# Two-layer cross attention on one core: casts of batches 2 and 3 on VectorE, another order of loads, and VectorE's normalise ahead of its statistics

## The chip, the cores and the metric

The kernel runs on one core of a Trainium2 chip. Such a core has five engines with a queue of instructions each, all in order: TensorE (PE, matrix products, with PEld for its weight loads), VectorE (DVE), ScalarE (ACT), GpSimd (POOL) and SyncE (SP), which here only issues DMA transfers. They wait for each other on semaphores. The metric is the device time of one execution in microseconds, the lower the better.

## The reference

Two cross attentions follow each other, over 8 batches. Cut to what matters:

```python
# layer 0: x (8, 256, 128) queries, latent = ctx (8, 512, 64)
q = x @ Wq + bq; k = latent @ Wk + bk; v = latent @ Wv + bv
w = softmax(q @ k.T * scale, axis=1)          # over the queries
y = w @ v + x
x = (y - mean(y)) * rsqrt(var(y) + 1e-6) * gamma + beta
# layer 1: x queries, the same ctx for keys and values
Q = x @ Wq1 + bq1; K = ctx @ Wk1 + bk1; V = ctx @ Wv1 + bv1
out = x + softmax(Q @ K.T * scale, axis=-1) @ V @ Wo1 + bo1
```

## The kernel before

All of it is one program over 8 batches, with each engine's order written out by hand: a loop over `i` on each engine, in which every step works on the batch `i` minus its own offset, so the batches pass through in a pipeline. Products of weights are made first (`W0`, `W1`, `Wvo`, and the small `bg` vectors), so that a batch's queries meet the context directly.

For batch b, layer 0: TensorE makes `G0` from `x` (`mm_g0`, L382); ScalarE rounds it to `g0_hh` (`round_g0`, L611), VectorE writes the rounded remainder to `g0_lq` (`low_g0`, L747), ScalarE copies `g0_hh` to the upper partitions (`repeat_g0`, L663). The scores `S0` are products of high and low parts (`mm_s0`, L411 and L412) in two halves h. VectorE takes maxima (`max0`, L759), ScalarE the exponentials with their sums (`exp0`, L619 and L621), VectorE the reciprocals of the sums (`invert_z0`, L766), POOL multiplies the context by them (`divide_ctx`, L273, tile `ctxz`). TensorE makes `RT` and `Y` (`mm_rT`, L511; `mm_y`, L523), VectorE copies and adds `x` (`copy_rT`, L849; `add_x`, L786), and takes mean and variance (`variance`, L774 and L777). POOL makes the reciprocal of the standard deviation (`invert_std`, L283 to L289). The normalise of tile half 0 is VectorE's (`norm`, L834), that of half 1 ScalarE's (L654); both write `yn`.

Layer 1: TensorE transposes `yn` (`mm_ynT`, L425), makes `G1` (`mm_g1`, L432), which is split like `G0` (L631, `low_g1` L752, `repeat_g1` L853). Then come scores (`mm_s1`, L445 and L446), maxima (L792), exponentials (L639), a transpose of them (`mm_w1T`, L459), the values (`mm_r1T`, L477), the output product (`mm_out`, L535) and the residual sum (`write_out`, L815). The residual is prepared on POOL (`residual1`, L298 and L302) with `bias_bc`, which `add_bias_rows` (L741, L742, VectorE) makes from a product and from `shift_bc`, a sum of two loaded rows (L334, POOL).

The context comes in three forms: `ctxT_sb` as loaded, its rounded upper part in `cT_h1` (`round_cT_h1`, L843, VectorE) and in the upper half of `cT_hl` (`round_cT_hl`, the upper cast: VectorE L839 for batch 0, ScalarE L659 for 1 to 5), and the remainder in the lower half of `cT_hl` (`low_cT`, L264, POOL). For batches 6 and 7 both casts are done by DMAs that POOL issues (L311, L315). `mm_s0(b)` waits for all of them, the last through the counters `cT_r`, `cT_ra`, `cT_r1` and `cT_ready`.

SP issues the loads in a fixed order, grouped by `LOADS` (L60): batches 4 and 5 are one load of each tensor, and so are 6 and 7; "scores" loads are `xT` and `ctxT`, "values" loads `ctx` and `x`.

In its iteration i VectorE runs, in this order: `repeat_g1(i-6)`, `variance(i-4)`, `copy_rT(i-3)`, `norm(i-5)`, `max0(i-1)` of half 0, `invert_z0(i-2)` of half 1, `low_g0(i)`, `max0(i-1)` of half 1, `add_x(i-3)`, `invert_z0(i-1)` of half 0, `low_g1(i-5)`, with layer 1's steps between. POOL runs `divide_ctx(i)` of half 0, `invert_std(i-2)`, `divide_ctx(i)` of half 1, `residual1(i-4)`, `low_cT(i+2)`, and then what stands there for single iterations.

Of the kernel before, what the change touches and what calls it, by code (L numbers as in the profile page):

```python
# [56 lines left out]
EARLY = 6  # L57
FP = 1

LOADS = [(0, 1), (1, 2), (2, 3), (3, 4), (4, 6), (6, 8)]  # L60


def build(nc, xT, xr, ctxT, ctx, packA, packB, wv0, residual, out):
    es = ExitStack()
    with es:
# [150 lines left out]
        @block.sync  # L216
        def _(sp):
            sp.dma_start(pa[:, :], packA).then_inc(pa_in, 16)
            sp.dma_start(xT_sb[:, 0:T], xT[:, 0:T]).then_inc(x_in[0], 16)


            def load_scores(n):
                lo, hi = LOADS[n]
                sp.dma_start(xT_sb[:, lo * T:hi * T], xT[:, lo * T:hi * T]).then_inc(x_in[n], 16)
                sp.dma_start(ctxT_sb[0:L, lo * M:hi * M], ctxT[:, lo * M:hi * M]).then_inc(cT_in[n], 16)

            def load_values(n):
                lo, hi = LOADS[n]
                sp.dma_start(ctx_sb[:, lo:hi], ctx[:, lo:hi]).then_inc(c_in[n], 16)
                sp.dma_start(x_sb[:, lo:hi], xr[:, lo:hi]).then_inc(xr_in[n], 16)  # L230

            load_scores(1)
            load_values(0)
            load_scores(2)
            sp.dma_start(wv0_sb[:, :], wv0).then_inc(small_in, 16)
            load_values(1)
            sp.dma_start(pb[:, :], packB).then_inc(pb_in, 16)
            load_scores(3)
            sp.dma_start(res_sb[:, :, :], residual).then_inc(res_in, 16)
            load_values(2)  # L240
            load_scores(4)
            load_values(3)
            load_scores(5)
            load_values(4)
            load_values(5)
            for b in range(B - 1):
                sp.wait_ge(o_ready, b + 1)
                sp.dma_start(out[b].rearrange("(n p) e -> p n e", p=P), o_sb[:, b % 2]).then_inc(stored[b % 2], 16)
            sp.wait_ge(o_7_ready[1], 1)
            sp.dma_start(out[B - 1, P:T], o_sb[:, 1, 1]).then_inc(stored[1], 16)  # L250
            sp.wait_ge(stored[0], 16 * B // 2)
            sp.wait_ge(stored[1], 16 * B // 2)
            sp.wait_ge(stored_last, 16)

        @block.gpsimd
        def _(pool):
# [52 lines left out]
            def cast_cT_h1(n):  # L309
                lo, hi = LOADS[n]  # L310
                pool.dma_start(cT_h1[0:L, lo:hi], ctxT[:, lo * M:hi * M].rearrange("l (b m) -> l b m", m=M)).then_inc(cT_h1_cast[n], 16)  # L311

            def cast_cT_hl(n):
                lo, hi = LOADS[n]
                pool.dma_start(cT_hl[L:2 * L, lo:hi], ctxT[:, lo * M:hi * M].rearrange("l (b m) -> l b m", m=M)).then_inc(cT_hl_cast[n], 16)  # L315
# [10 lines left out]
            for i in range(-4, B + 5):  # L326
                if_batch(divide_ctx, i, 0)
                if_batch(invert_std, i - 2)
                if_batch(divide_ctx, i, 1)
                if_batch(residual1, i - 4)  # L330
                if_batch(low_cT, i + 2)
                if i == 1:
                    pool.wait_ge(res_in, 16)
                    pool.tensor_tensor(shift_bc[:, :], res_sb[:, 1], res_sb[:, 2], ALU.add).then_inc(shift_bc_ready, 1)  # L334
                if i == 2:
                    cast_cT_h1(5)
                if i == 3:
                    cast_cT_hl(5)

        @block.tensor  # L340
        def _(pe):
# [44 lines left out]
            def mm_s0(b, h):  # L386
                if b >= 1:
                    pe.wait_ge(w0_ready[h], b)
                if b < FP:
                    pe.wait_ge(g0_f_ready, b + 1)  # L390
                    pe.wait_ge(cT_in[load_of(b)], 16)
                    if b == 0:
                        pe.wait_ge(bias_rows, 1)
                    for c in range(2 * h, 2 * h + 2):
                        last = t.matmul(S0[:, c], ctxT_sb[:, b * M + c * P:b * M + (c + 1) * P], g0_f[:, :], start=True, stop=True)
                    last.then_inc(s0_mm[h], 1)
                    return
                pe.wait_ge(g0_ready, b + 1 - FP)
                if b == 1:
                    pe.wait_ge(bias_rows, 2)  # L400
                if b == 3:
                    pe.wait_ge(bias_rows_late, 2)
                pe.wait_ge(cT_ready, b + 1)
                if b < EARLY:
                    pe.wait_ge(cT_ra, b)
                    pe.wait_ge(cT_r1, b + 1)
                else:
                    pe.wait_ge(cT_hl_cast[load_of(b)], 16)
                    pe.wait_ge(cT_h1_cast[load_of(b)], 16)
                for c in range(2 * h, 2 * h + 2):  # L410
                    t.matmul(S0[:, c], cT_hl[:, b, c * P:(c + 1) * P], g0_hh[:, b % 2], start=True, stop=False)  # L411
                    last = t.matmul(S0[:, c], cT_h1[:, b, c * P:(c + 1) * P], g0_lq[:, b % 2], start=False, stop=True)  # L412
                last.then_inc(s0_mm[h], 1)
# [20 lines left out]
            def mm_s1(b, n):  # L434
                pe.wait_ge(g1_ready, b + 1)
                if b == 0:
                    pe.wait_ge(prep_act, 3)
                    pe.wait_ge(prep_dve, ADDED)
                if b < FP:
                    pe.wait_ge(cT_ready, b + 1)  # L440
                    pe.wait_ge(cT_r, b + 1)
                    pe.wait_ge(cT_r1, b + 1)
                if b >= 1:
                    pe.wait_ge(w1_ready[n], b)
                t.matmul(S1[:, n], g1_hh[:, b % 2, n * P:(n + 1) * P], cT_hl[:, b], start=True, stop=False)  # L445
                t.matmul(S1[:, n], g1_lq[:, b % 2, n * P:(n + 1) * P], cT_h1[:, b], start=False, stop=True).then_inc(s1_mm[n], 1)  # L446
# [140 lines left out]
        def _(act):  # L587
# [69 lines left out]
            def round_cT_hl(b):  # L657
                act.wait_ge(cT_in[load_of(b)], 16)
                a.activation(cT_hl[L:2 * L, b], ctxT_sb[0:L, b * M:(b + 1) * M], ACT.Copy).then_inc(cT_ra, 1)  # L659
# [27 lines left out]
            for i in range(-3, B + 4):  # L687
                if_batch(norm, i - 2, 1)
                if i == 2:
                    copy_weights()  # L690
                if_batch(round_g0, i + 3)
                if i == -2:
                    round_cT_hl(1)
                    repeat_g0(1)
                if_batch(copy_r1T, i - 5)
                if_batch(copy_w1T, i - 4)
                if_batch(copy_ynT, i - 2)
                if_batch(exp0, i + 2, 0)
                if_batch(exp1, i - 3, 1)
                if_batch(round_g1, i - 2)  # L700
                if_batch(exp1, i - 3, 0)
                if i + 3 > 1:
                    if_batch(repeat_g0, i + 3)
                if_batch(exp0, i + 2, 1)
                if 2 <= i + 4 < EARLY:
                    round_cT_hl(i + 4)
            copy_r1T_7(1)
            copy_r1T_7(0)
            act.wait_ge(o_7_ready[0], 1)
# [3 lines left out]
        def _(dve):  # L713
# [149 lines left out]

            for i in range(-1, B + 6):
                if_batch(repeat_g1, i - 6)
                if_batch(variance, i - 4)
                if i == 5:
                    scale_bias()
                if_batch(copy_rT, i - 3)
                if_batch(norm, i - 5, 0)  # L870
                if_batch(invert_z1, i - 7)
                if_batch(max0, i - 1, 0)
                if_batch(copy_w1T, i - 7)
                if_batch(invert_z0, i - 2, 1)
                if_batch(max1, i - 6, 1)
                if i < B + 5:
                    if_batch(write_out, i - 8)
                if i > 1:
                    if_batch(low_g0, i)
                if i == 4:  # L880
                    round_cT_h1(5)
                if i == 3:
                    scale_weights()
                if_batch(max1, i - 6, 0)
                if i == B + 5:
                    write_out(5)
                if_batch(max0, i - 1, 1)
                if i == -1:
                    round_cT_hl(0)
                if_batch(add_x, i - 3)  # L890
                if_batch(invert_z0, i - 1, 0)
                if_batch(low_g1, i - 5)
                if i == 5:
                    add_bias_rows()
                if i < 4:
                    if_early(round_cT_h1, i + 1)
                if i == 0:
                    low_g0(1)
# [52 lines left out]
```

## Time and profile before

| | us |
|---|---|
| median of 3 runs | 78.06 (77.3 to 81.17) |
| the profiled execution | 78.09 |
| its span, first to last instruction | 76.2 |
| busy in the span: PE / DVE / ACT / POOL | 70.7 / 60.8 / 55.7 / 43.7 |

The profile is that of one execution. Times in its rows count from the start of the span. A matmul's end is modelled, so a busy TensorE isn't one at its peak; idle time of an engine is put down to what released it last. The duration of an instruction can overlap the next one on the same engine, so the distance of two starts is often a little less than the duration.

### The profile page before, as it was taken

The page shows a single profiled execution, that of the slowest core. Times are in us where ns is not written, and L with a number is a line of the kernel's source. Part 1 is how long each engine was busy: PE and PEld are TensorE (multiplying, and loading weights), DVE is VectorE, ACT ScalarE, POOL GpSimd, SP SyncE. Part 2 cuts the span into 40 slices and gives each one's busy share as a digit, 9 for nine tenths or more (in the row PEclk, how much of TensorE's full clock was granted, in tenths as well). Part 3 has the DMA queues.
Part 4 walks back from the last instruction along what each step waited for, and adds up shares of the span by engine and source line. Part 5 has one row for each costly group of instructions (what it writes and reads, how often), then busy time and mean ns, then how long its engine had stood idle before and what let it go on. Part 6 is the DMA issues. An engine that isn't in the chain of part 4 may idle for free.

```text
span 76.2 us, 1721 instructions
## 1 busy us (share of the span) xinstructions
PE 70.7 (93%) x434; PEld 51.7 (68%) x434; DVE 60.8 (80%) x180; ACT 55.7 (73%) x161; POOL 43.7 (57%) x84
## 2 busy tenths in 40 slices
PE   4999789999989969999999999999999989999970
PEld 3757474978758638688569947856976758486940
DVE  4456868599988899999968995976988988797640
ACT  3316899999999967999995987475278694939420
POOL 5938339386998949967964745652830890510200
DMA  0798889999934040000000020020002020100222
GB/s 11 241 256 243 223 245 311 181 266 182 322 101 131 0 138 4 0 0 0 0 0 9 0 69 0 0 69 4 0 14 63 0 73 0 46 23 0 77 69 69
DMA packets 5943, 6.55 MB, mean 86 GB/s; under 512 B 621, under 2 KB 4526, under 8 KB 5934
## 3 DMA queue, kind: packets, MB, share of 16 engines
q1 hardware_dynamic: 5550, 5.72, 28.5%
q0 software_dynamic: 160, 0.52, 2.3%
q10 hardware_dynamic: 224, 0.20, 0.8%
q8 instruction: 4, 0.07, 0.4%
q14 instruction: 5, 0.04, 0.2%
HBM read 5.39 MB, written 1.05 MB: 85 GB/s over the span
## 4 chain that ended last, share of the span: by engine, by line
PE 66%; ACT 16%; DVE 8%; issue 6%; DVEq 0%; ACTq 0%
PE WT L459 10%; PE WT L511 10%; PE bank L477 8%; PE S L445 5%; PE S L446 5%; PE S L347 4%; PE bank L432 4%; ACT w L621 4%; ACT w L619 4%; PE bank L535 4%; ACT g_hh L611 3%; PE bank L382 3%; PE WT L523 3%; ACT cT_hl L659 3%; DVE nmax L759 3%
## 5 line engine op out<-in xcount | busy, mean ns | idle before, releaser
L511 PE MATMUL WT<-w,ctxz 128*65 128x256 f32 x64 | 15.3, 381 | 0.0
L511 PEld LDWEIGHTS WT<-w,ctxz 128*65 128x65 f32 x64 | 8.4, 137 | 5.2 <-issue 1.2
L759 DVE TENSOR_REDUCE nmax<-S 128x2 f32<-128x512 f32 x16 | 10.9, 682 | 1.0 <-PE S L412 0.8
L273 POOL TENSOR_TENSOR ctxz<-ctx_sb,rz 128x130 f32<-128x130 f32 x16 | 7.2, 449 | 7.4 <-DVE rz L766 7.2
L639 ACT ACTIVATE w<-S,nmax 128x512 f32<-128x512 f32 x16 | 11.0, 687 | 0.2 <-DVE nmax L792 0.2
L792 DVE TENSOR_REDUCE nmax<-S 128x1 f32<-128x512 f32 x16 | 10.8, 677 | 0.2 <-PE S L446 0.2
L264 POOL TENSOR_TENSOR cT_hl<-ctxT_sb,cT_h 64x512 fp32r<-64x512 f32 x8 | 10.1, 1264 | 1.6 <-DVE cT_h L843 1.6
L646 ACT ACTIVATE w1T<-WT 128x512 f32<-128x512 f32 x8 | 4.8, 597 | 8.3 <-PE WT L459 8.3
L302 POOL TENSOR_TENSOR x1b<-x1g,bias_bc 128x256 f32<-128x256 f32 x8 | 5.8, 726 | 7.8 <-DVE o_sb L815 7.5
L459 PE MATMUL WT<-ident,w 128*128 128x128 f32 x64 | 9.7, 276 | 0.0
L411 PE MATMUL S<-g_hh,cT_hl 128*128 128x256 f32 x28 | 8.7, 332 | 1.0 <-ACT w L621 0.7
L459 PEld LDWEIGHTS WT<-ident,w 128*128 128x128 f32 x64 | 7.5, 140 | 3.1 <-issue 1.8
L619 ACT ACTIVATE w<-S,nmax 128x256 f32<-128x256 f32 x16 | 7.5, 471 | 0.5 <-DVE nmax L759 0.2
L445 PE MATMUL S<-cT_hl,g_hh 128*128 128x512 f32 x16 | 7.8, 489 | 0.0
L621 ACT ACTIVATE w<-S,nmax 128x256 f32<-128x256 f32 x16 | 7.5, 470 | 0.0
L412 PE MATMUL S<-g_lq,cT_h 97*128 97x256 f32 x28 | 7.3, 282 | 0.0
L411 PEld LDWEIGHTS S<-g_hh,cT_hl 128*128 128x128 f32 x28 | 5.3, 190 | 2.3 <-ACT w L621 1.9
L477 PE MATMUL bank<-w1T,ctx_sb 128*64 128x256 f32 x48 | 6.5, 391 | 0.3 <-issue 0.3
L446 PE MATMUL S<-cT_h,g_lq 97*128 97x512 f32 x16 | 6.4, 398 | 0.0
L283 POOL TENSOR_SCALAR var_eps<-mv 128x2 f32<-128x2 f32 x8 | 1.6, 197 | 7.9 <-DVE mv L777 7.8
L805 DVE COPY w1T<-WT 128x512 f32<-128x512 f32 x8 | 5.4, 677 | 0.8 <-PE WT L459 0.8
L298 POOL TENSOR_TENSOR x1g<-yn,res_sb 128x256 f32<-128x256 f32 x8 | 5.9, 735 | 0.0
(99 smaller groups left out, 165.0 us busy)
## 6 DMA issues: line engine op xcount, KB each, us to landing
out<-o_sb SPq DMA_DIRECT2D x7, 128.0 KB, 1.8
ctx_sb<-in_ctx SPq DMA_DIRECT2D x4, 130.0 KB, 4.0
ctx_sb<-in_ctx SPq DMA_DIRECT2D x2, 260.0 KB, 8.8
xT_sb<-in_xT SPq DMA_DIRECT2D x4, 128.0 KB, 3.6
x_sb<-in_xr SPq DMA_DIRECT2D x4, 128.0 KB, 4.0
xT_sb<-in_xT SPq DMA_DIRECT2D x2, 256.0 KB, 6.8
ctxT_sb<-in_ctxT SPq DMA_DIRECT2D x2, 256.0 KB, 7.8
x_sb<-in_xr SPq DMA_DIRECT2D x2, 256.0 KB, 8.9
```

The costliest lines, as they stand in the source:

```text
L264: pool.tensor_tensor(cT_hl[0:L, b], ctxT_sb[0:L, b * M:(b + 1) * M], cT_h1[0:L, b].bitcast(F32), ALU.subtract).then_inc(cT_ready, 1)
L411: t.matmul(S0[:, c], cT_hl[:, b, c * P:(c + 1) * P], g0_hh[:, b % 2], start=True, stop=False)
L445: t.matmul(S1[:, n], g1_hh[:, b % 2, n * P:(n + 1) * P], cT_hl[:, b], start=True, stop=False)
L446: t.matmul(S1[:, n], g1_lq[:, b % 2, n * P:(n + 1) * P], cT_h1[:, b], start=False, stop=True).then_inc(s1_mm[n], 1)
L459: last = t.transpose(WT[:, n, c], w1[:, b % 2, n, c * P:(c + 1) * P], ident[:, :])
L477: last = t.matmul((R1T_5 if b == 5 else R1T)[half], ctx_sb[:, b, c, 0:L], w1T[:, b % 2, c], start=(c < 2), stop=(c >= 2))
L511: last = t.matmul(RT, ctxz[:, b % 2, c], w0[:, b % 2, c], start=(c == 0), stop=(c == NM - 1))
L619: a.activation(w0[:, b % 2, 2 * h], S0[:, 2 * h], ACT.Exp, bias=nmax0[:, b % 2, 2 * h:2 * h + 1], accum_out=z0[:, b % 2, 2 * h:2 * h + 1])
L621: a.activation(w0[:, b % 2, 2 * h + 1], S0[:, 2 * h + 1], ACT.Exp, bias=nmax0[:, b % 2, 2 * h + 1:2 * h + 2], accum_out=z0[:, b % 2, 2 * h ...
L639: a.activation(w1[:, b % 2, n], S1[:, n], ACT.Exp, bias=nmax1[:, b % 2, n:n + 1], accum_out=z1[:, b % 2, n:n + 1]).then_inc(w1_ready[n], 1)
L759: v.tensor_reduce(nmax0[:, b % 2, 2 * h:2 * h + 2], S0[:, 2 * h:2 * h + 2], AX.X, ALU.max, negate=True).then_inc(nmax0_ready[h], 1)
L792: v.tensor_reduce(nmax1[:, b % 2, n:n + 1], S1[:, n], AX.X, ALU.max, negate=True).then_inc(nmax1_ready[n], 1)
```

## The change

- The upper casts of batches 2 and 3 go from ScalarE to VectorE, ahead of `max0(1)` and `max0(2)`; ScalarE keeps 1, 4 and 5, that of 5 behind `norm(0, 1)`; `copy_weights` follows an iteration later. The waits of `mm_s0` are counted anew.
- Batches 4 and 5 are loaded apart; SP's order is changed, with `ctx` and `x` as loads of their own.
- `norm` of half 0 stands ahead of `variance` on VectorE from batch 1 on.
- `shift_bc` is made on POOL in iteration 3 in place of 1; `add_bias_rows` stands in VectorE's iteration 5 behind `invert_z0(3, 1)`, ahead of `low_g0(5)`, in place of its end.
- `mm_s1(0, 1)` no longer waits for the bias rows and `Wvo`; `mm_s1(0, 0)` does.

```diff
-LOADS = [(0, 1), (1, 2), (2, 3), (3, 4), (4, 6), (6, 8)]
+LOADS = [(0, 1), (1, 2), (2, 3), (3, 4), (4, 5), (5, 6), (6, 8)]
...
             load_scores(1)
-            load_values(0)
             load_scores(2)
+            load_context(0)
             sp.dma_start(wv0_sb[:, :], wv0).then_inc(small_in, 16)
-            load_values(1)
+            load_scores(3)
+            load_context(1)
+            load_x(0)
             sp.dma_start(pb[:, :], packB).then_inc(pb_in, 16)
-            load_scores(3)
+            load_scores(4)
+            load_context(2)
+            load_x(1)
+            load_scores(5)
             sp.dma_start(res_sb[:, :, :], residual).then_inc(res_in, 16)
...
                 if_batch(low_cT, i + 2)
-                if i == 1:
+                if i == 3:
                     pool.wait_ge(res_in, 16)
                     pool.tensor_tensor(shift_bc[:, :], res_sb[:, 1], res_sb[:, 2], ALU.add).then_inc(shift_bc_ready, 1)
                 if i == 2:
-                    cast_cT_h1(5)
+                    cast_cT_h1(6)
                 if i == 3:
-                    cast_cT_hl(5)
+                    cast_cT_hl(6)
...
+                if b in (2, 3):
+                    pe.wait_ge(cT_r, b)
+                elif b < EARLY:
+                    pe.wait_ge(cT_ra, b if b == 1 else b - 2)
                 if b < EARLY:
-                    pe.wait_ge(cT_ra, b)
                     pe.wait_ge(cT_r1, b + 1)
...
                 if b == 0:
+                    pe.wait_ge(prep_dve, PREPARED)
+                if b == 0 and n == 0:
                     pe.wait_ge(prep_act, 3)
                     pe.wait_ge(prep_dve, ADDED)
...
                 if_batch(norm, i - 2, 1)
                 if i == 2:
+                    round_cT_hl(5)
+                if i == 3:
                     copy_weights()
...
                 if_batch(exp0, i + 2, 1)
-                if 2 <= i + 4 < EARLY:
-                    round_cT_hl(i + 4)
+                if i == 0:
+                    round_cT_hl(4)
...
                 if_batch(repeat_g1, i - 6)
+                if i > 5:
+                    if_batch(norm, i - 5, 0)
                 if_batch(variance, i - 4)
                 if i == 5:
                     scale_bias()
                 if_batch(copy_rT, i - 3)
-                if_batch(norm, i - 5, 0)
+                if i == 5:
+                    norm(0, 0)
                 if_batch(invert_z1, i - 7)
+                if i in (2, 3):
+                    round_cT_hl(i)
                 if_batch(max0, i - 1, 0)
...
                 if_batch(invert_z0, i - 2, 1)
                 if_batch(max1, i - 6, 1)
                 if i < B + 5:
                     if_batch(write_out, i - 8)
+                if i == 5:
+                    add_bias_rows()
                 if i > 1:
                     if_batch(low_g0, i)
...
                 if_batch(low_g1, i - 5)
-                if i == 5:
-                    add_bias_rows()
```

## Rows read from the trace of the kernel before

**Rows 1.** The page's head.
```profile
span 76.2 us, 1721 instructions
```

**Rows 2.** Busy by stretch: us, PE, PEld, DVE, ACT, POOL, clock, DMA share, GB/s.
```profile
10.00:15.00 5.00, 4.67 (x31) 3.48 (x29) 3.43 (x10) 4.85 (x16) 2.70 (x5) 1.00 1.00 253
28.00:29.00 1.00, 0.42 (x3) 0.30 (x3) 1.00 (x3) 0.07 (x1) 0.92 (x3) 1.00 0.10 25
30.00:35.00 5.00, 5.00 (x32) 3.82 (x31) 4.93 (x16) 4.94 (x15) 4.13 (x8) 1.00 0.01 2
```

**Rows 3.** The chain that ended last, around 28 us: start us, us, what.
```profile
28.19 0.34 DVE yn L834
28.54 0.04 issue
28.58 0.44 PE bank L425 x2
```

**Rows 4.** Timeline, TensorE: start us, us, line, operation, count, idle before and releaser.
```profile
5.71 1.06 PE L382 MATMUL bank<-xT_sb,W 128*97 128x256 f32 x2
...
8.51 0.60 PE L382 MATMUL bank<-xT_sb,W 128*97 128x256 f32 x2
...
13.19 0.35 PE L411 MATMUL S<-g_hh,cT_hl 128*128 128x256 f32 x1 [0.16 <-ACT g_hh L663]
...
26.21 0.47 PE L411 MATMUL S<-g_hh,cT_hl 128*128 128x256 f32 x1
...
28.58 0.44 PE L425 MATMUL bank<-ident,yn 128*128 128x128 f32 x2 [0.64 <-DVE yn L834]
...
32.91 0.36 PE L411 MATMUL S<-g_hh,cT_hl 128*128 128x256 f32 x1
```

**Rows 5.** Timeline, ScalarE: cast and rounding of `G0`, copy of batch 6.
```profile
14.16 0.63 ACT L659 ACTIVATE cT_hl<-ctxT_sb 64x512 fp32r<-64x512 f32 x1
14.82 0.56 ACT L611 ACTIVATE g_hh<-bank,bg_high,high_g 97x256 fp32r<-97x256 f32 x1
...
32.28 0.41 ACT L663 ACTIVATE g_hh<-g_hh 64x256 fp32r<-64x256 f32 x1
```

**Rows 6.** Timeline, VectorE: casts, and its iterations 3, 5 and 6.
```profile
5.93 1.07 DVE L843 CAST cT_h<-ctxT_sb 64x512 fp32r<-64x512 f32 x1 [0.61 <-DMA ctxT_sb<-in_ctxT]
...
9.71 0.40 DVE L843 CAST cT_h<-ctxT_sb 64x512 fp32r<-64x512 f32 x1
...
16.11 0.68 DVE L759 TENSOR_REDUCE nmax<-S 128x2 f32<-128x512 f32 x1
...
23.37 0.15 DVE L766 RECIPROCAL rz<-z 128x2 f32<-128x2 f32 x1
23.86 0.48 DVE L747 SCALAR_TENSOR_TENSOR g_lq<-bank,bg,g_hh 97x256 fp32r<-97x256 f32 x1 [0.35 <-ACT g_hh L611]
...
26.02 0.29 DVE L741 TENSOR_TENSOR bias_bc<-S,shift_bc 64x128 f32<-64x128 f32 x1
...
26.67 0.41 DVE L853 CAST g_hh<-g_hh 64x256 fp32r<-64x256 f32 x1
```

**Rows 7.** Timeline, POOL: its long subtractions, the shift sum, iterations 2 to 4.
```profile
11.62 1.26 POOL L264 TENSOR_TENSOR cT_hl<-ctxT_sb,cT_h 64x512 fp32r<-64x512 f32 x1
...
16.39 0.44 POOL L334 TENSOR_TENSOR shift_bc<-res_sb 128x128 f32<-128x128 f32 x1
...
18.21 0.19 POOL L283 TENSOR_SCALAR var_eps<-mv 128x2 f32<-128x2 f32 x1 [0.44 <-DVE mv L777]
...
24.29 0.40 POOL L273 TENSOR_TENSOR ctxz<-ctx_sb,rz 128x130 f32<-128x130 f32 x1
24.65 1.26 POOL L264 TENSOR_TENSOR cT_hl<-ctxT_sb,cT_h 64x512 fp32r<-64x512 f32 x1
25.86 0.62 POOL L315 DMA_DIRECT2D cT_hl<-in_ctxT  x1
...
27.91 0.19 POOL L283 TENSOR_SCALAR var_eps<-mv 128x2 f32<-128x2 f32 x1 [0.99 <-DVE mv L777]
...
31.35 1.27 POOL L264 TENSOR_TENSOR cT_hl<-ctxT_sb,cT_h 64x512 fp32r<-64x512 f32 x1
```

More of the change, by code:

```diff
@@ L225, in load_scores, with load_context, load_x @@
                 sp.dma_start(ctxT_sb[0:L, lo * M:hi * M], ctxT[:, lo * M:hi * M]).then_inc(cT_in[n], 16)
-            def load_values(n):
+            def load_context(n):
                 lo, hi = LOADS[n]
                 sp.dma_start(ctx_sb[:, lo:hi], ctx[:, lo:hi]).then_inc(c_in[n], 16)
+            def load_x(n):
+                lo, hi = LOADS[n]
                 sp.dma_start(x_sb[:, lo:hi], xr[:, lo:hi]).then_inc(xr_in[n], 16)
             load_scores(1)
-            load_values(0)
             load_scores(2)
+            load_context(0)
             sp.dma_start(wv0_sb[:, :], wv0).then_inc(small_in, 16)
-            load_values(1)
+            load_scores(3)
+            load_context(1)
+            load_x(0)
             sp.dma_start(pb[:, :], packB).then_inc(pb_in, 16)
-            load_scores(3)
+            load_scores(4)
+            load_context(2)
+            load_x(1)
+            load_scores(5)
             sp.dma_start(res_sb[:, :, :], residual).then_inc(res_in, 16)
[L240 to L245, printed above, removed]
+            load_context(3)
+            load_x(2)
+            load_context(4)
+            load_x(3)
+            load_scores(6)
+            load_x(4)
+            load_context(5)
+            load_x(5)
+            load_context(6)
+            load_x(6)
             for b in range(B - 1):
```

## The prediction

> **What bounds the kernel now.** I read the page's head first: a span of 76.2 us [rows 1]. The profiled execution took 78.09 us, so 1.89 us lie around the span; the median of the three runs is 78.06, and the sum below, made against 78.09, needs no shift. The busy time by stretches [rows 2] shows both TensorE (5.00 of 5 us) and VectorE (4.93) full from 30 to 35 us. The chain that ended last lies on ScalarE and VectorE up to a normalise at 28.19 and passes from there to TensorE [rows 3], on which it stays to the last product. So whatever the change does is decided before some 35 us; afterwards TensorE, which executes in order, carries an offset unchanged to the end.
>
> Next the timelines of the front. TensorE [rows 4] starts the scores of batch 2 (13.19), 5 (26.21) and 6 (32.91); its one long wait, 0.64 us before 28.58, ends on `yn`, VectorE's normalise of batch 1. ScalarE [rows 5] is back to back there, with a 0.63 us cast as the last work of an iteration. POOL [rows 7] runs from the standard deviation of batch 0 (18.21) to the DMA issue at 25.86 with no wait of its own: 7.65 us in one piece.
>
> **The change part by part.**
>
> *Casts of batches 2 and 3.* ScalarE loses two of its 0.63 us casts, 1.3 us with their gaps. VectorE gets both [rows 6]: its cast of 64x512 took 0.40 at 9.71, but 1.07 at 5.93 beside POOL's subtraction, so 0.40 to 1.07. The first goes between the cast at 9.71 and batch 1's maximum, where VectorE waits for the scores; the second costs 0.4 ahead of batch 2's maximum, where ScalarE would come 1.3 us early. I take 0.40, because at both places POOL works on short `ctxz` products, not on the long subtraction.
>
> The 1.3 us are not paid out in full. Batch 2's scores need POOL's `low_cT(2)` (11.62 + 1.26 = 12.88 [rows 7]), released by a reciprocal that doesn't move. So they start at 12.95 instead of 13.19, batch 3's `G0` is complete at 14.1, and ScalarE rounds it at 14.15 instead of 14.82 [rows 5]: 0.67 gained. VectorE's second maximum of batch 2 goes from 16.11 to 15.53 [rows 6], and with it everything up to the first statistics: 0.57 earlier. Bounds: 0 (slow casts) to 1.3 (ScalarE alone decides).
>
> The GPSIMD Engine Reference of the Trainium skill (1. Specifications) says that GpSimd shares its SBUF interfaces with VectorE and that VectorE instructions in a two-port mode contend with it. The cast at 5.93, which overlaps POOL's work, agrees.
>
> *Casts of batches 4 and 5.* ScalarE's cast of 4 stays; that of 5 moves behind `norm(0, 1)`, and `copy_weights` (0.55 us) moves an iteration later. All lies in ScalarE's queue before batch 5's scores, which will wait longer for something else (below): nothing. Without that cover, 0.6.
>
> *Loads.* The same 4.76 MB in another order, four more issues on SP at some 0.45 us, 1.9 in all. Counted in bytes, the scores' operands come earlier; behind `packB` are now 1.86 MB (1.74 before), behind `x` of batch 0 1.56 (0.88), behind `x` of batch 1 2.38 (1.43), behind the residual 2.83 (2.18). At 253 GB/s [rows 2] from about 2 us on these are in at some 10, 9, 12 and 14 us. The first users: `packB`'s products just before 14.8, `add_x(0)` behind the maximum at 16.11, `add_x(1)` an iteration later, the sum of the residual rows at 25. So nothing, with 4 us to spare; VectorE's wait of 0.6 us before 5.93 [rows 6] ends on a load that keeps its place.
>
> *The shift sum and the bias rows.* This part sets the result. `shift_bc` (0.44 us) goes on POOL from iteration 1 to iteration 3, behind `low_cT(5)` and ahead of the second DMA issue. `add_bias_rows`, which waits for it, goes on VectorE from the end of iteration 5 to its middle, straight behind `invert_z0(3, 1)`. But that reciprocal releases POOL's `ctxz` of batch 3, and POOL then still has `ctxz` (0.36), `low_cT(5)` (1.22) and the sum (0.44) to do [rows 7]. So by program order VectorE must stand 2.0 us, however early both come. In fact POOL comes later: its unbroken 7.65 us now start at 17.65 (18.21 - 0.57), end at 25.30, and the sum at 25.74. VectorE is there at 23.25 (23.52 before, less some 0.25; the bias product on TensorE holds the rest back) [rows 6]. The wait is 2.5 us.
>
> Behind it on VectorE are the two bias rows (0.64, moved, not new), `low_g0(5)`, a maximum, `add_x(2)`, a reciprocal, `low_g1(0)` and `repeat_g1(0)`. ScalarE's `repeat_g0(5)` waits for the first, TensorE's batch 5 scores for that: 27.3 instead of 26.21 [rows 4]. Bias rows from 25.74 and `low_g0(5)` at 26.4 instead of 23.86; from there to the old place of the bias rows (26.02) it is 2.16 less some 0.15 of waiting, so `repeat_g1(0)` at 28.4 instead of 26.67: VectorE is 1.73 us late, and as it is full until 35 us, it doesn't catch up.
>
> *Normalise ahead of statistics.* `norm(1, 0)` now follows `repeat_g1(0)` directly: 28.85 instead of 28.19 [rows 3]. The 0.64 us wait that it is to remove is replaced by a longer one. The statistics come 0.33 later still (a normalise is 0.34 [rows 3]).
>
> *What is late next.* In the old trace, statistics of batch 2 released POOL at 27.91, 1.24 after `repeat_g1(0)`; now 28.4 + 1.24 + 0.33 = 29.95. From there POOL needs 4.71 us (27.91 to 32.62 [rows 7]) until `low_cT(6)` is done, which batch 6's scores require: 34.65 instead of 32.91, **+1.74 us**. ScalarE would have them at 34.2 (`repeat_g0(6)` 32.28 + 0.41 [rows 5], 1.5 later with VectorE's maximum), so POOL decides. Behind 34.65 the operands of the next products, VectorE's and ScalarE's, are late by no more than that, and TensorE is dense: 78.09 + 1.74 = **79.8 us**.
>
> **The rivals.**
>
> *The wait never forms (other side).* If the sum were done before VectorE asks, at some 23.3 us, the full 1.3 of ScalarE and the 0.64 before 28.58 would be gained: 76.15 us. For it: both gaps are real rows. Against it: the sum stands behind work that VectorE itself releases 2.0 us earlier. 6%.
>
> *The wait is half absorbed.* The front gains 1.0 or more instead of 0.57, the wait shrinks to its floor of 2.0, and ScalarE, not POOL, decides batch 6: +1.3 - 0.45 = +0.85, 78.9 us. For it: with VectorE standing still POOL's work may run shorter. Against: POOL had no wait in its 7.65 us, and `low_cT` took 1.26 or 1.27 in each row [rows 7]. 19%.
>
> *Slow casts.* At 1.07 each the front gain goes (-0.57) and the wait ends that much later: +2.3, 80.4 us. For it the cast at 5.93; against it that POOL has only short products there. 10%.
>
> *TensorE's clock falls.* TensorE gets a wait of 1.4 us before batch 5's scores and shorter ones up to 34.65. At the start its `G0` pair took 1.06 us (5.71) and from 8.51 on 0.60 [rows 4], after some 6 us of work from 1.05; so a fall to the lower of its two levels (1.2 of 2.4 GHz) would cost about 0.43 x 6 = 2.6 us more: 82.4. Against it: in 28 to 29 us TensorE was busy 0.42 of 1 us, the granted clock is 1.00 (2.4 GHz) [rows 2], and later products keep their speed. 5%. TensorE: Matmul & The Clock Gate of the Trainium skill (Why this matters for your kernels) warns that idle gaps between bursts lower the clock; the trace's 0.64 us gap shows no such fall.
>
> **How the numbers follow.** The forecast as worked out, 79.2 to 80.4, gets 60%. Measured changes under about 2% can't be told from none; 2% over 78.06 is 79.6, inside this band: I put 34 of the 60 above it, 26 below. Slower: 34 + 10 + 5 = 49%. Same: 26 + 19 = 45%. Faster: 6%. The range 78.6 to 80.9 leaves out the first rival (6), the clock (5) and the ends of the others (9).
>
> **What would show it.** Right: in the new profile VectorE waits some 2.5 us at its bias rows for POOL's shift sum, near 23.2 to 25.7; TensorE then waits before the scores of batches 5 and 6, and batch 6 starts about 34.6. Batch 2's scores start near 12.95, and ScalarE waits about 0.5 us near 13.6. Wrong: no such wait; or batch 6 before 33.9 in spite of it, which would mean that POOL or ScalarE had room that I didn't see; or casts of 1 us on VectorE; or rows of TensorE at twice their length behind 27 us.

## The result, and the profile after

| | before | after |
|---|---|---|
| median, us | 77.76 (77.3 to 81.17, 4 runs) | 79.91 (79.83 to 80.17, 4 runs) |
| ratio of the times | | 1.0303 [1.023, 1.0376] |
| the profiled execution, us | 78.09 | 80.17 |
| its span, us | 76.2 | 78.3 |
| its mean granted clock | 1.000 | 0.978 |

The changed kernel is slower, by 2.15 us between these medians and by some 2.3 us against the 77.56 to 77.64 us that before took beside the experiments. The ratios here and below leave out single executions far slower than the others of their kernel, such as the 81.17 us of before. The head of its page, and TensorE's clock in 40 slices of the span:

```profile
span 78.3 us, 1724 instructions
PE 71.7 (92%) x434; PEld 52.2 (67%) x434; DVE 61.9 (79%) x182; ACT 54.4 (69%) x159; POOL 43.2 (55%) x84
PEclk9999999999999985799999999999999999999999
```

The totals say little: the same number of matmuls, VectorE 1.1 us busier, ScalarE 1.3 less. The list of waits names what is new (engine, line, what it waited for: us in total, times, longest):

```profile
DVE bias_bc L760 <- POOL shift_bc L346: 2.8, 1, 2.8
...
ACT g_hh L680 <- DVE g_lq L766: 2.1, 1, 2.1
...
PE S L426 <- issue: 1.8, 2, 1.5
```

VectorE stands once for 2.8 us, then ScalarE 2.1 us for VectorE, then TensorE 1.5 us. VectorE's timeline around it (start us, us, line, operation, idle before), with its casts at the front, is to be compared with [rows 6]:

```profile
9.06 0.40 DVE L862 CAST cT_h<-ctxT_sb 64x512 fp32r<-64x512 f32 x1
9.49 0.52 DVE L858 CAST cT_hl<-ctxT_sb 64x512 fp32r<-64x512 f32 x1
10.03 0.69 DVE L778 TENSOR_REDUCE nmax<-S 128x2 f32<-128x512 f32 x1
...
11.89 0.88 DVE L862 CAST cT_h<-ctxT_sb 64x512 fp32r<-64x512 f32 x1
...
13.14 0.42 DVE L858 CAST cT_hl<-ctxT_sb 64x512 fp32r<-64x512 f32 x1
...
22.43 0.15 DVE L785 RECIPROCAL rz<-z 128x2 f32<-128x2 f32 x1
25.34 0.29 DVE L760 TENSOR_TENSOR bias_bc<-S,shift_bc 64x128 f32<-64x128 f32 x1 [2.76 <-POOL shift_bc L346]
25.66 0.29 DVE L761 TENSOR_TENSOR bias_bc<-S,shift_bc 64x128 f32<-64x128 f32 x1
25.99 0.48 DVE L766 SCALAR_TENSOR_TENSOR g_lq<-bank,bg,g_hh 97x256 fp32r<-97x256 f32 x1
...
27.89 0.29 DVE L872 CAST g_hh<-g_hh 64x256 fp32r<-64x256 f32 x1
28.21 0.35 DVE L853 TENSOR_SCALAR yn<-y,mv,rstd 128x128 f32<-128x128 f32 x1
```

POOL's timeline, against [rows 7]. From the statistics at 17.37 it runs to the end of the shift sum at 25.30 without a wait; the reciprocal at 22.43 yields what its `ctxz` at 23.27 needs, behind which `low_cT(5)` and the sum still come. When VectorE begins to wait at 22.58, POOL is still at work on the standard deviation of batch 1, for 0.69 us more:

```profile
11.23 1.26 POOL L276 TENSOR_TENSOR cT_hl<-ctxT_sb,cT_h 64x512 fp32r<-64x512 f32 x1
...
17.37 0.19 POOL L295 TENSOR_SCALAR var_eps<-mv 128x2 f32<-128x2 f32 x1 [0.43 <-DVE mv L796]
...
23.27 0.40 POOL L285 TENSOR_TENSOR ctxz<-ctx_sb,rz 128x130 f32<-128x130 f32 x1
23.64 1.26 POOL L276 TENSOR_TENSOR cT_hl<-ctxT_sb,cT_h 64x512 fp32r<-64x512 f32 x1
24.86 0.44 POOL L346 TENSOR_TENSOR shift_bc<-res_sb 128x128 f32<-128x128 f32 x1
...
29.26 0.19 POOL L295 TENSOR_SCALAR var_eps<-mv 128x2 f32<-128x2 f32 x1 [1.30 <-DVE mv L796]
...
32.62 1.26 POOL L276 TENSOR_TENSOR cT_hl<-ctxT_sb,cT_h 64x512 fp32r<-64x512 f32 x1
```

TensorE's timeline, against [rows 4]: the second `G0` pair, then the scores of batches 1, 2, 5 and 6, and between the last two the transposes of `yn` of batch 1:

```profile
5.30 0.66 PE L394 MATMUL bank<-xT_sb,W 128*97 128x256 f32 x2
...
8.99 0.38 PE L426 MATMUL S<-g_hh,cT_hl 128*128 128x256 f32 x1 [0.65 <-ACT w L638]
...
12.70 0.36 PE L426 MATMUL S<-g_hh,cT_hl 128*128 128x256 f32 x1 [0.29 <-issue]
...
27.02 0.36 PE L426 MATMUL S<-g_hh,cT_hl 128*128 128x256 f32 x1 [1.53 <-issue]
...
28.80 0.49 PE L440 MATMUL bank<-ident,yn 128*128 128x128 f32 x2
...
34.62 0.36 PE L426 MATMUL S<-g_hh,cT_hl 128*128 128x256 f32 x1
```

Busy time by stretch, the columns of [rows 2]. TensorE does nothing from 26 to 27, and from 29 to 32 us its granted clock is 0.50, the lower level of 1.2 GHz:

```profile
25.00:26.00 1.00, 0.49 (x3) 0.04 (x1) 0.60 (x3) 0.00 (x0) 0.88 (x2) 1.00 0.00 0
26.00:27.00 1.00, 0.00 (x0) 0.01 (x1) 1.00 (x3) 0.41 (x1) 0.00 (x0) 1.00 0.33 82
...
28.00:29.00 1.00, 0.94 (x5) 0.58 (x4) 0.97 (x6) 0.95 (x6) 0.00 (x0) 0.97 0.02 0
29.00:30.00 1.00, 1.00 (x4) 0.77 (x3) 1.00 (x4) 0.82 (x2) 0.66 (x3) 0.50 0.00 0
30.00:35.00 5.00, 5.00 (x26) 4.07 (x26) 4.42 (x13) 3.90 (x13) 3.99 (x7) 0.77 0.01 2
```

**A common zero.** These spans don't begin alike. In the profiled run of before, the `G0` pair at 5.71 took 1.06 us [rows 4]; here the pair at 5.30 took 0.66. So the scores of batch 1 start at 8.99 here and there at

```profile
9.64 0.38 PE L411 MATMUL S<-g_hh,cT_hl 128*128 128x256 f32 x1 [0.54 <-ACT w L621]
```

The profiles here start them anywhere from 8.99 to 9.64. The one edit ahead of them is the order of the loads; with the loads alone they started at 9.59 (experiment 11), and with the old loads once at 9.01 (experiment 5), so the order isn't the reason. So below, places are also given from the start of batch 1's scores: batch 6's scores are at 32.91 - 9.64 = 23.27 before and at 34.62 - 8.99 = 25.63 after.

### The profile page after: what moved, and what is told of

Read it like the earlier page. It is cut to its first block, busy times and chain, and to the rows that moved or that the text cites. A ratio compares the mean times of both kernels' runs of the same rounds, so it can differ in the third digit from the quotient of the medians.

```text
span 78.3 us, 1724 instructions
## 1 busy us (share of the span) xinstructions
PE 71.7 (92%) x434; PEld 52.2 (67%) x434; DVE 61.9 (79%) x182; ACT 54.4 (69%) x159; POOL 43.2 (55%) x84
## 4 chain that ended last, share of the span: by engine, by line
PE 57%; DVE 13%; issue 8%; POOL 7%; DMA 5%; ACT 5%; SPq 2%; DVEq 0%; POOLq 0%; ACTq 0%
PE WT L528 12%; PE WT L476 8%; PE S L462 6%; PE bank L494 5%; DMA ctxT_sb<-in_ctxT 5%; PE S L463 4%; PE bank L447 4%; PE WT L540 3%; PE S L426 3%; PE bank L552 3%; PE S L427 2%; PE bank L440 2%; DVE g_lq L771 2%; POOL rstd L298 2%; DVE nmax L778 2%
## 5 line engine op out<-in xcount | busy, mean ns | idle before, releaser
L648 ACT ACTIVATE g_hh<-bank,bg_high,high_g 97x256 fp32r<-97x256 f32 x8 | 4.5, 566 | 2.3 <-PE bank L447 2.2
```

## The experiments

Each run on the chip had the kernel before beside it, with medians of 77.56 to 77.64 us. All of them in one table; the last two columns count from the start of batch 1's scores in the profiled run (batch 6's scores less that start; the span's end less that start). Brackets hold 95% intervals.

| | kernel | median us | ratio to before | batch 1 | batch 6 | end |
|---|---|---|---|---|---|---|
| | before | 77.76 | | 9.64 | 23.27 | 66.6 |
| | after | 79.91 | 1.0303 | 8.99 | 25.63 | 69.3 |
| 1 | after, shift sum early | 77.1 | 0.9935 [0.9909, 0.9961] | 9.01 | 22.31 | 66.2 |
| 2 | after, shift sum ahead of `low_cT(5)` | 78.9 | 1.017 [1.0112, 1.0227] | 9.00 | 23.92 | 67.8 |
| 3 | after, TensorE kept busy | 79.95 | 1.0294 [1.0246, 1.0342] | 9.01 | 25.13 | 69.0 |
| 4 | before, bias part alone | 81.95 (four runs of unlike clocks; the profiled one at a mean of 0.958) | | 9.32 | 28.22 | 71.4 |
| 5 | before, casts alone | 77.63 | 1.0021 [0.9995, 1.0047] | 9.01 | 23.16 | 66.5 |
| 6 | before, normalise ahead alone | 78.44 | 1.0112 [1.008, 1.0144] | 9.48 | 23.37 | 67.2 |
| 7 | 1, normalise behind | 76.52 | 0.9896 [0.9843, 0.9949] | 9.01 | 22.22 | 65.6 |
| 8 | 1, cast of batch 2 earlier | 77.04 | 0.9921 [0.9891, 0.9951] | 9.01 | 22.04 | 65.9 |
| 9 | 7 and 8 | 76.56 | 0.9867 [0.9826, 0.9908] | 9.41 | 21.97 | 65.4 |
| 10 | after, normalise behind | 79.83 | 1.0267 [1.02, 1.0334] | 9.36 | 25.02 | 68.4 |
| 11 | before, loads alone | 77.63 | 1.0016 [0.9988, 1.0045] | 9.59 | 23.28 | 66.5 |
| 12 | 4, TensorE kept busy | 80.19 | 1.0319 [1.0278, 1.0361] | 9.56 | 25.41 | 68.7 |

**1. The shift sum back in iteration 1.**

```diff
-                if i == 3:
+                if i == 1:
                     pool.wait_ge(res_in, 16)
                     pool.tensor_tensor(shift_bc[:, :], ...)
```

> The changed kernel, with the shift sum back in POOL's iteration 1, the bias rows where the change puts them. Theory 'the wait for the shift sum': VectorE no longer stands 2.8 us before its bias rows, TensorE has no 1.5 us wait before the scores of batch 5, and the rest of the change is left with its gain: ratio to the kernel before 0.975 to 0.985, 76.0 to 76.8 us. Rival 'the rest of the change costs' (casts on VectorE, loads, normalise ahead): time stays above 78.5 us. Rival 'loads': the residual rows come too late for iteration 1 and POOL waits for a DMA there, batch 2's work is late by that wait.

77.1 us (77.06 to 77.4, 7 runs): 2.8 us less than after, 0.5 less than before, but not the 76.0 to 76.8 expected. VectorE doesn't wait at the bias rows, and batch 6's scores come 3.30 us earlier than in after:

```profile
22.57 0.29 DVE L760 TENSOR_TENSOR bias_bc<-S,shift_bc 64x128 f32<-64x128 f32 x1
...
30.37 0.89 DVE L872 CAST g_hh<-g_hh 64x256 fp32r<-64x256 f32 x1
...
31.32 0.35 PE L426 MATMUL S<-g_hh,cT_hl 128*128 128x256 f32 x1
```

The place of one 0.44 us sum on POOL makes the whole slowdown; the rest of the change gains a little.

**2. Half the wait.** The sum stays in iteration 3, but ahead of `low_cT(5)`.

```diff
-                if_batch(low_cT, i + 2)
                 if i == 3:
...
                     pool.tensor_tensor(shift_bc[:, :], ...)
+                if_batch(low_cT, i + 2)
```

> The changed kernel, with the shift sum ahead of the subtraction for batch 5 in POOL's iteration 3, not behind it. Theory 'the wait': it is shorter by that subtraction, 1.26 us, so about 1.5 us, and the time falls by 1.0 to 1.3 us to 78.6 to 78.9. Rival 'POOL decides anyway': the subtraction and all of POOL behind it come 0.44 us later, and the time stays within 0.4 us of the changed kernel's 79.9.

The wait shrinks to 1.55 us and the time to 78.9 (78.64 to 79.32). Waits of 0, 1.55 and 2.76 us go with 77.1, 78.9 and 79.9 us. The rows of the wait, of POOL's `low_cT(6)` and of batch 6's scores:

```profile
24.14 0.29 DVE L760 TENSOR_TENSOR bias_bc<-S,shift_bc 64x128 f32<-64x128 f32 x1 [1.55 <-POOL shift_bc L345]
...
31.45 1.26 POOL L276 TENSOR_TENSOR cT_hl<-ctxT_sb,cT_h 64x512 fp32r<-64x512 f32 x1
...
32.92 0.36 PE L426 MATMUL S<-g_hh,cT_hl 128*128 128x256 f32 x1 [0.68 <-ACT g_hh L680]
```

The last row puts its wait down to ScalarE's copy, but that one began at 31.77 and took 0.41. POOL's subtraction ends at 31.45 + 1.26 = 32.71, 0.21 before the product: POOL decides here.

**3. Is it the clock?** Twelve products that nothing reads keep TensorE busy while it would wait.

```diff
+                if i == 4:
+                    pe.wait_ge(prep_dve, PREPARED)
+                    keep_busy(12, S1[:, 1, 256:512])
```

> The changed kernel, with 12 idle products of 128x256 in bf16 on TensorE between the work of batch 3 and the scores of batch 5, into a part of a PSUM bank that nobody reads; they take about 1.3 us, the length of TensorE's wait there. Theory 'the wait': TensorE's wait is filled, the granted clock stays 1.00 from 29 to 32 us, and the time stays 79.5 to 80.2, because POOL's subtraction for batch 6 ends at 33.9 us anyway. Rival 'the clock': what the changed kernel lost is the stretch at 0.50 from 29 to 32.4 us; with the clock at 1.00 it falls by 0.7 us or more, below 79.3.

79.95 us (79.76 to 80.37), the same as after, although the clock is now full from 25 to 35 us. Busy by stretch, and then the timeline with POOL's `low_cT(6)`, ScalarE's copy and batch 6's scores:

```profile
29.00:30.00 1.00, 1.00 (x8) 0.72 (x6) 1.00 (x4) 0.84 (x2) 0.61 (x3) 1.00 0.00 0
```

```profile
32.66 1.27 POOL L276 TENSOR_TENSOR cT_hl<-ctxT_sb,cT_h 64x512 fp32r<-64x512 f32 x1
...
33.00 0.42 ACT L683 ACTIVATE g_hh<-g_hh 64x256 fp32r<-64x256 f32 x1
...
34.14 0.35 PE L426 MATMUL S<-g_hh,cT_hl 128*128 128x256 f32 x1 [0.66 <-ACT g_hh L683]
```

Once more the product follows 0.21 us behind POOL's end (33.93). In after, TensorE at 1.2 GHz filled the same stretch and reached batch 6 0.5 us later (25.63 against 25.13), which cost the whole next to nothing. The four runs of after agree: mean clocks of 0.978, 0.996, 0.978 and 1.0 gave 80.17, 79.98, 79.83 and 79.83 us.

**4. The bias part alone**, in the kernel before: the later shift sum, the bias rows in the middle of iteration 5, and the waits of `mm_s1`.

```diff
-                if i == 1:
+                if i == 3:
...
                     pool.tensor_tensor(shift_bc[:, :], ...)
...
+                if i == 5:
+                    add_bias_rows()
                 if i > 1:
                     if_batch(low_g0, i)
...
-                if i == 5:
-                    add_bias_rows()
```

> The kernel before, with this part of the change alone: shift sum in POOL's iteration 3, bias rows in the middle of VectorE's iteration 5, and the waits of the first layer 1 scores for them. Theory 'the wait': it forms here too, 2.5 to 3 us on VectorE, and costs more than in the changed kernel, since nothing is gained ahead of it: 79.9 to 80.6 us, ratio 1.025 to 1.035. Rival 'the combination': without the casts on VectorE the wait is covered by ScalarE's lateness, and the time stays within 1% of before.

VectorE waits 2.85 us for POOL, as in after. But the time was 82.62, 82.01 and 81.89 us in runs with a mean clock of 0.957 or 0.958, against the 79.9 to 80.6 expected, and 79.7 in one with 1.0. In the first of them TensorE waits 1.49 us before batch 5's scores and 0.56 before the transposes of batch 1, and then has 1.2 GHz from 30 to 36 us, for instance from 33 to 34:

```profile
26.05 0.29 DVE L743 TENSOR_TENSOR bias_bc<-S,shift_bc 64x128 f32<-64x128 f32 x1 [2.85 <-POOL shift_bc L334]
...
30.26 0.69 PE L425 MATMUL bank<-ident,yn 128*128 128x128 f32 x2 [0.56 <-DVE yn L836]
```

```profile
33.00:34.00 1.00, 1.00 (x5) 0.82 (x4) 0.46 (x1) 0.00 (x0) 1.00 (x2) 0.50 0.00 0
```

So here, unlike in after, the clock seemed to cost 2 us more. Experiment 12 tests that.

**5. The casts alone**, in the kernel before, with the waits of `mm_s0` counted anew.

```diff
-                if 2 <= i + 4 < EARLY:
+                if 4 <= i + 4 < EARLY:
                     round_cT_hl(i + 4)
...
+                if i in (2, 3):
+                    round_cT_hl(i)
                 if_batch(max0, i - 1, 0)
```

> The kernel before with the casts of batches 2 and 3 on VectorE and nothing else of the change. Theory 'front gain small': the first of them stands in front of batch 1's first maximum by 0.2 to 0.3 us, and casts beside POOL's subtraction take up to 0.9 us in place of 0.40; ScalarE then waits for TensorE and VectorE, so little of its 1.3 us is gained: ratio 0.990 to 1.000, batch 5's scores 0.0 to 0.5 us earlier measured from batch 1's. Rival 'ScalarE decides the front' (the prediction's 0.57 and up to 1.3): ratio 0.983 to 0.993, batch 5's scores 0.6 us earlier or more.

77.63 us in 10 runs beside 77.6 in 15: nothing gained. VectorE's `low_g0(5)` shows where it went:

```profile
23.24 0.48 DVE L750 SCALAR_TENSOR_TENSOR g_lq<-bank,bg,g_hh 97x256 fp32r<-97x256 f32 x1 [0.69 <-ACT g_hh L614]
```

From batch 1's scores it is at 23.24 - 9.01 = 14.23, before at 23.86 - 9.64 = 14.22. VectorE comes 0.33 us earlier and waits 0.69 for ScalarE's rounding instead of 0.35 [rows 6]. In experiment 1 the bias rows (0.65) stand in this gap, and `low_g0(5)` follows without a wait. The bias rows there with an early sum, but without the casts, weren't tried.

**6. Normalise ahead of statistics alone**, in the kernel before (batch 0's keeps its place, behind the statistics).

```diff
+                if i > 5:
+                    if_batch(norm, i - 5, 0)
                 if_batch(variance, i - 4)
...
                 if_batch(copy_rT, i - 3)
-                if_batch(norm, i - 5, 0)
+                if i == 5:
+                    norm(0, 0)
```

> The kernel before with the normalise of half 0 ahead of the statistics from batch 1 on, and nothing else. Theory 'it removes TensorE's wait of 0.64 us before the transposes of batch 1': the normalise starts 0.7 us earlier than before, and the wait goes; but POOL's standard deviation of batch 2 starts 0.3 us later and with it the subtraction for batch 6: ratio 0.990 to 0.997. Rival 'no gain': the room is given back at batch 6's scores, ratio 0.997 to 1.004.

78.44 us, 0.8 slower, which neither the theory nor the rival allowed for. The 0.64 us wait of [rows 4] is gone (the transposes start at 27.64, without one), and batch 6's scores are only 0.10 later, counted from batch 1. The loss lies behind them. `copy_rT(4)` now stands behind the normalise as well, and the next transposes wait for it:

```profile
32.85 0.36 PE L411 MATMUL S<-g_hh,cT_hl 128*128 128x256 f32 x1 [0.51 <-ACT g_hh L663]
...
33.70 0.40 DVE L849 COPY rT<-WT 65x256 f32<-65x256 f32 x1
...
34.25 0.63 PE L459 MATMUL WT<-ident,w 128*128 128x128 f32 x4 [0.24 <-DVE rT L849]
```

**7. Experiment 1 with normalise behind again.**

```diff
-                if i > 5:
-                    if_batch(norm, i - 5, 0)
                 if_batch(variance, i - 4)
...
                 if_batch(copy_rT, i - 3)
-                if i == 5:
-                    norm(0, 0)
+                if_batch(norm, i - 5, 0)
```

> The changed kernel with the shift sum back in POOL's iteration 1 (as in e1_shift_early), and the normalise behind the statistics again, as before the change. Theory: the normalise ahead is worth 0.3 to 0.7 us there, so 77.4 to 77.8 us against 77.1. Rival 'VectorE is full from 25 to 37 us and the order of two of its steps doesn't matter': 77.0 to 77.2 us.

76.52 us, 0.6 less than experiment 1 where 0.3 to 0.7 more was expected. Three of the four runs took 76.48 to 76.54 us, less than any of experiment 1; the fourth took 77.34, and the intervals of the ratios overlap. What settles the sign is the trace and experiment 6. The same transposes wait for nothing:

```profile
32.37 0.63 PE L476 MATMUL WT<-ident,w 128*128 128x128 f32 x4
```

The last two columns of the table show it through all runs. From batch 6's scores to the end, kernels with normalise ahead lose some 0.6 us against before (experiments 1, 2, 3, 6 and 8: 66.2 - 22.31 = 43.9 for the first, against 66.6 - 23.27 = 43.3), the others with a full clock 0.1 or nothing (5, 7, 9, 10, 11, 12).

**8. Experiment 1 with the cast of batch 2 half an iteration earlier**, ahead of the reciprocal.

```diff
-                if i in (2, 3):
-                    round_cT_hl(i)
+                if i == 3:
+                    round_cT_hl(3)
...
                 if_batch(add_x, i - 3)
+                if i == 1:
+                    round_cT_hl(2)
                 if_batch(invert_z0, i - 1, 0)
```

> The changed kernel with the shift sum back in POOL's iteration 1, and the cast of batch 2 on VectorE one iteration earlier, into the 0.3 us in which VectorE waits for the first exponentials, so that it no longer stands before batch 1's first maximum. Theory 'the cast stood in the way': that maximum starts 0.25 us earlier, POOL's subtraction for batch 2 too, and the time falls by 0.2 to 0.3 us below e1_shift_early's 77.1. Rival 'VectorE decides later anyway' (full from 25 to 37 us): the front is shorter by that much, the time falls as much; rival 'front covered': no change, 77.0 to 77.2.

Batch 2's scores start at 12.46 instead of 12.72, with batch 1's at 9.01 in both, but the median is 77.04 beside 77.1 (five of the six runs took 76.78 to 77.22, one 78.76): the intervals overlap, and at most 0.3 us of it reaches the end (65.9 against 66.2).

**9. Experiments 7 and 8 together**, shown against experiment 1.

```diff
-                if i > 5:
-                    if_batch(norm, i - 5, 0)
...
-                if i == 5:
-                    norm(0, 0)
+                if_batch(norm, i - 5, 0)
...
-                if i in (2, 3):
-                    round_cT_hl(i)
+                if i == 3:
+                    round_cT_hl(3)
...
+                if i == 1:
+                    round_cT_hl(2)
```

> The changed kernel with the shift sum in POOL's iteration 1, the normalise behind the statistics, and the cast of batch 2 on VectorE an iteration earlier: what the runs so far speak for. Theory: the parts add up, 76.5 us of e7_early_norm_behind less up to 0.25 of the cast: 76.2 to 76.5, ratio 0.982 to 0.987. Rival 'one engine's room is used up': no better than e7_early_norm_behind, 76.4 to 76.7.

76.56 us (76.25 to 76.88), 1.3% under before and not to be told from experiment 7.

**10. After, with normalise behind and the wait left in** (the edit of 7 made to after).

```diff
-                if i > 5:
-                    if_batch(norm, i - 5, 0)
...
-                if i == 5:
-                    norm(0, 0)
+                if_batch(norm, i - 5, 0)
```

> The changed kernel with its wait for the shift sum, and only the normalise put behind the statistics again. Theory 'normalise ahead costs 0.6 us here too': 79.2 to 79.5 us against 79.9. Rival: behind the longer wait TensorE needs the normalise first, its transposes of batch 1 come 0.6 us later, and it stays at 79.7 to 80.2; the granted clock may then fall for longer, as in e4_bias_only, and the time go to 81 or more.

A median of 79.83 us (79.31 to 80.02 in three runs, 84.18 in a fourth with a mean clock of 0.979): no difference by the times. From batch 1's start, which was 0.37 later in its profiled run, the end is 0.9 us earlier than in after and 0.6 earlier than in experiment 3. The times alone leave open how much of that is real. TensorE has both waits of experiment 4 here, 1.54 us and 0.57 us, and in the profiled run the clock stays at 1.00 all the same:

```profile
27.39 0.35 PE L426 MATMUL S<-g_hh,cT_hl 128*128 128x256 f32 x1 [1.54 <-issue]
...
29.91 0.44 PE L440 MATMUL bank<-ident,yn 128*128 128x128 f32 x2 [0.57 <-DVE yn L853]
```

```profile
30.00:31.00 1.00, 1.00 (x7) 0.83 (x8) 1.00 (x3) 0.62 (x2) 0.86 (x3) 1.00 0.00 0
```

The run of 84.18 us was not profiled; with about the mean clock of after (0.978, 80.17 us) it took 4 us more, and why isn't known.

**11. The loads alone**, in the kernel before.

```diff
-LOADS = [(0, 1), (1, 2), (2, 3), (3, 4), (4, 6), (6, 8)]
+LOADS = [(0, 1), (1, 2), (2, 3), (3, 4), (4, 5), (5, 6), (6, 8)]
```

(and SP's new order)

> The kernel before with the new order of loads and batches 4 and 5 loaded apart, and nothing else. Theory 'loads cost nothing': ratio 0.995 to 1.005, no new wait of an engine for a DMA. Rival 'the changed kernel started 0.65 us earlier because of them': batch 1's scores start at 9.0 us in place of 9.3 to 9.6, ratio 0.990 to 0.995.

77.63 us, ratio 1.0016: nothing, and every column of the table is that of before within 0.1.

**12. The bias part alone, with TensorE kept busy**: experiment 4 with the edit of 3.

> The kernel of e4_bias_only (shift sum and bias rows moved, nothing else of the change) with 12 idle products on TensorE in its wait before batch 5's scores. Theory 'the clock is a second cost there': three of the four runs of e4_bias_only had a mean granted clock of 0.957 and took 81.9 to 82.6 us, the fourth 1.000 and 79.7; with the wait filled all runs have 0.99 or more and take 79.5 to 80.0. Rival 'the time follows something else': runs above 81 us remain with the clock at 1.00.

80.19 us (79.66 to 80.22; 79.5 to 80.0 was expected), with the clock full:

```profile
33.00:34.00 1.00, 1.00 (x7) 0.61 (x6) 1.00 (x4) 1.00 (x3) 1.00 (x2) 1.00 0.00 0
```

So in experiment 4 the fallen clock cost some 1.8 us on top by the times (82.01, the middle one of its three runs at the lower clock, against 80.19) and 2.6 by the profiles (71.4 against 68.7), and the bias part itself makes 2.2 (68.7 against 66.6 from batch 1's scores).

## Why the prediction was right, and where it wasn't

**The wait at the bias rows: right, and shown.** 2.5 us were predicted, 2.76 measured, by the path described: the sum stands in POOL's unbroken work, behind the `ctxz` that needs VectorE's reciprocal and behind `low_cT(5)`. The 0.27 more comes from the front term below: POOL began this work 0.19 us earlier, not 0.57, though it then took 7.93 us (17.37 to 25.30) where the sum had 8.09. The floor of 2.0 us by program order was not what bound: POOL came to that `ctxz` 0.69 us after VectorE began to wait, so no run shows the floor by itself. Experiments 1 and 2 take away all or half of it, and the time follows; experiment 12 makes it with the bias part alone. VectorE's arrival, 0.25 us earlier by the forecast, was 0.29 earlier from batch 1's scores (22.58 - 8.99 against 23.52 - 9.64).

**The front gain of the casts: mis-sized.** 0.57 us at the first statistics were predicted, within bounds of 0 to 1.3. Measured from batch 1's scores, the statistics reach POOL 0.19 us earlier (17.37 - 8.99 = 8.38 against 18.21 - 9.64 = 8.57). Two steps failed. One is that `low_cT(2)` is "released by a reciprocal that doesn't move": the cast at 9.49 put the maximum off, and `low_cT(2)` began 2.24 us behind batch 1's scores instead of 1.98. So batch 2's scores came 0.16 later (3.71 against 3.55), not 0.24 earlier. The other is the cost of a cast beside POOL. The moved casts took 0.52 and 0.42, near the 0.40 assumed, though the first was held by a short `ctxz` product (9.22 to 9.72 in after), which the text took to cost nothing. But with ScalarE freed of its cast VectorE runs ahead, and `round_cT_h1` now falls into POOL's subtraction (11.23 to 12.49), where it took 0.88 instead of 0.40 [rows 6]. The rival of slow casts was thus half true, of a cast that the change doesn't touch. SBUF — State Buffer of the Trainium skill (Who interferes with whom) makes this sharing a lock: the later of the two instructions stands until the earlier is done. The trace is near that: the cast at 11.89 ended at 12.77, POOL's subtraction at 12.49, so 0.28 was left behind it, a little less than the 0.40 of a cast alone. With the casts as the only edit, even the 0.3 us gained on VectorE became a longer wait for ScalarE (experiment 5). The mark set for ScalarE appeared, a wait of 0.62 us for `G0` before its rounding at 13.89; but that rounding is 0.28 earlier from batch 1's scores (4.90 against 14.82 - 9.64 = 5.18), not 0.67.

**Normalise ahead of statistics: wrong in its place.** The text put 0.33 us on POOL's chain and said that behind batch 6's scores the operands are late by no more. Experiment 6 shows 0.10 at batch 6 and some 0.6 behind it, because `copy_rT` is pushed back and the transposes of the next iteration wait for it; experiment 7 gets 0.6 back. This step names a wait that the change removes (0.64) but missed the one that it makes.

**What decides batch 6: POOL, as predicted, where the clock is full.** In experiments 2, 3 and 6 the product starts 0.21 us behind the end of `low_cT(6)`, with ScalarE's copy done before it. In the profile after itself TensorE came last: the subtraction ended at 33.88, 0.74 us before the product. The forecast of 34.65 and the 34.62 measured are nearer than they deserve, then: that run started 0.65 earlier, and TensorE at 1.2 GHz took what was left. From batch 1's scores the delay is 1.86 us in experiment 3, beside the 1.74 of the sum.

**The total.** 79.8 forecast, 79.91 measured; that they meet so closely is partly luck, as two errors offset each other. The sum was made against the profiled 78.09, a run with a late start, when most runs of before lie at 77.5 to 77.8; and it left out the 0.6 behind batch 6. From batch 1's scores the end is 2.4 us later in experiment 3 (69.0 against 66.6), not 1.74.

**Loads: right**, nothing (experiment 11). The later cast of batch 5 and `copy_weights` were not tried apart. **The waitless rival** would have given 76.15; without the wait experiment 1 stands at 77.1, and 76.5 once normalise is behind. **The rival of the clock**: given 5%, it came, and with it one of the text's signs of being wrong, longer rows of TensorE behind 27 us (the four products of `mm_y` at 30.15 took 1.06 us, in experiment 3 0.61). The text leaned on a gap of 0.64 us that did nothing, and took 2.6 us as the price, from a `G0` pair of 1.06 us beside which the record has a granted clock of 1.00. The clock did fall behind the 1.53 us wait of TensorE (busy 0.49 and 0.00 of the two us from 25 on), for some 3 us, and cost little there, because TensorE then waited less for POOL. In experiment 4, where a second wait followed (0.56 us before the transposes at 30.26), the clock fell for 6 us, and that cost 1.8; but experiment 10 had both waits without a fall in its profile, so what decides isn't shown. TensorE: Matmul & The Clock Gate of the Trainium skill (Why this matters for your kernels) warns of idle gaps between bursts of matmuls; these traces agree in that a fall followed one of 1.53 us, but in experiment 10 a gap of 1.54 us passed with the clock at 1.00.

## What to carry to other kernels

When an engine is to wait for a small result of another, look what stands ahead of that result in the other's queue: if part of it is released by the waiter itself, some wait is there by program order, whatever the durations (argued from the order; here the other engine's lateness came on top). Work taken from one of several engines in step gained nothing by itself here (experiment 5); with the bias rows in the gap that it opens, their input made in iteration 1 and normalise left behind, the kernel takes 76.5 us, 1.0 to 1.3% under the kernel before. And removing one visible wait by reordering a full engine delays what stood in between: look who waits for that.

## What the runs showed of the hardware that was not expected

- VectorE's casts slow down beside a POOL instruction under way: 64x512 took 0.40 at 9.06 and 0.88 at 11.89 in after; 64x256 took 0.29 at 27.89 in after and 0.89 at 30.37 in experiment 1, inside POOL's `low_cT(6)` (29.84 to 31.11). It is not a fixed factor. In the first 40 us of all 14 traces each cast lengthened in this way ended 0.27 to 0.29 us (64x512) or 0.14 to 0.17 us (64x256) behind POOL's instruction, whether that was the subtraction, a short `ctxz` product or the shift sum; so what a cast loses depends on how much of POOL's instruction is still to run.
- A wait of 1.5 us on TensorE was followed by a clock of 1.2 GHz in the profiled runs of after and of experiment 4 and not in that of experiment 10; the mean clocks of the four runs of after (0.978, 0.996, 0.978 and 1.0) suggest that it differs from run to run of one kernel too. Three microseconds at half clock were nearly free where TensorE would have waited for POOL anyway.
- The first 9 us vary by 0.65 us from run to run, with early `G0` pairs of 1.06 or 0.66 us while the granted clock reads 1.00 in both records. What decides that was not tried. A comparison of two single profiles needs a common zero behind it.
